# One more GpSimd drain between the last gathers and the last scatters of a graph layer

**Profiler page.** How to read it: one execution, slowest core, us unless ns; L and a number is a source line. 1 busy time by engine, 2 the same in 40 slices (tenths; PEclk the granted TensorE clock), 3 DMA queues, 4 the chain that set the end, 5 groups by cost and what they waited for, 6 DMA issues and landing times. The chain is left out here.

```text
span 3140.7 us, 33715 instructions
## 1 busy us (share of the span) xinstructions
PE 2100.9 (67%) x7292; PEld 1330.2 (42%) x7292; DVE 2225.6 (71%) x5465; ACT 1901.3 (61%) x6229; POOL 2077.3 (66%) x1989
## 2 busy tenths in 40 slices
PE   6900355555554546666666200899999999999999
PEld 4700233333333334444444100465555555655565
DVE  6883699999998887888887245576666666766522
ACT  2400588888886767777777133666666656666532
POOL 2417777777777777777773477777777777777300
PEclk9955576667775566676766655999999999999999
DMA  7510899999999999999997366666666666666400
GB/s 233 156 28 3 283 372 376 381 373 374 371 377 364 371 343 331 334 330 343 332 334 255 96 226 225 200 217 217 206 212 214 212 201 212 220 212 207 144 21 13
DMA packets 242217, 779.03 MB, mean 248 GB/s; under 512 B 69153, under 2 KB 117110, under 8 KB 215358
## 3 DMA queue, kind: packets, MB, share of 16 engines
q0 software_dynamic: 124960, 364.74, 36.3%
q1 hardware_dynamic: 100142, 398.00, 33.7%
q10 hardware_dynamic: 16911, 14.14, 1.8%
HBM read 399.48 MB, written 378.12 MB: 248 GB/s over the span
## 5 line engine op out<-in xcount | busy, mean ns | idle before, releaser
L1815 POOL DMA_INDIRECT e_rows<-scratch_table,k_src x1664 | 1728.4, 1039 | 523.1 <-issue 353.2
L1948 ACT ACTIVATE e_rows<-e_rows 128x64 f32<-128x64 f32 (+1 forms) x4160 | 1193.6, 371 | 3.4
L1925 DVE SCALAR_TENSOR_TENSOR e_ring<-e_ring,k_same,e_rows 128x520 f32<-128x520 f32 (+1 forms) x1560 | 965.2, 619 | 263.3 <-ACT e_rows L1948 185.5
L2351 PE MATMUL e_p_y<-e_wfo,e_h 128*121 128x256 f32 x1664 | 386.0, 386 | 29.2 <-DVE e_y L2137 28.4
L2351 PEld LDWEIGHTS e_p_y<-e_wfo,e_h 128*121 128x121 f32 x1664 | 308.7, 187 | 124.6 <-issue 62.9
L2325 PE MATMUL e_p_a<-e_xt,e_wf 128*128 128x484 f32 x832 | 358.4, 574 | 0.7 <-ACT e_xt L2279 0.7
L2337 PE MATMUL e_p_b<-e_h,e_wf 128*128 128x484 f32 x832 | 357.3, 572 | 0.0
L2264 ACT ACTIVATE e_h<-e_p_a,e_shift,e_scale 128x484 f32<-128x484 f32 x208 | 154.7, 751 | 223.4 <-PE e_p_a L2325 223.2
L1020 PE MATMUL e_p_kv<-e_wkv,nd_feat 128*121 128x512 f32 x208 | 185.7, 1044 | 117.2 <-DVE nd_feat L923 117.0
L2137 DVE SCALAR_TENSOR_TENSOR e_y<-e_p_y,e_w,e_y 121x256 f32<-121x256 f32 x416 | 180.7, 475 | 100.8 <-PE e_p_y L2351 100.8
L1894 DVE TENSOR_TENSOR e_rows<-e_rows,e_shared 128x4096 f32<-128x4096 f32 x52 | 229.7, 4417 | 19.7 <-ACT e_rows L1941 19.4
(11 more groups left out here) (423 smaller groups left out, 3407.9 us busy)
## 6 DMA issues: line engine op xcount, KB each, us to landing
scratch_rows_a<-e_ring SPq DMA_DIRECT2D x104, 2112.0 KB
scratch_rows_b<-e_ring SPq DMA_DIRECT2D x104, 1032.0 KB
e_rows<-scratch_table,k_src POOLq DMA_INDIRECT x1664
scratch_table<-na_frow ACTq DMA_DIRECT2D x52, 245.8 KB
scratch_table<-nd_feat SPq DMA_DIRECT2D x52, 124.8 KB
na_x<-in_x SPq DMA_DIRECT2D x13, 484.0 KB
e_wkv<-in_x SPq DMA_DIRECT2D x52, 121.0 KB
scratch_res<-e_wkv SPq DMA_DIRECT2D x52, 121.0 KB
```

The source lines that it names most:

```text
L1815: nc.gpsimd.indirect_dma_start(out=rows[:, n % B, g, :], out_offset=None, in_=table, in_offset=bass.IndirectOffsetOnAxis(ap=k.src[:, n * G ...
L1925: nc.vector.scalar_tensor_tensor(ring[:, i, j - c0, 0:W + H], prev, k.same[:, n * G + j:n * G + j + 1], rows[:, rb, j, 0:W + H], ALU.mult, ...
L1948: last = nc.scalar.activation(rows[:, rb, j, at], rows[:, rb, j, at], ACT.Copy, scale=rows[:, rb, j, W + h:W + h + 1])
L2351: last = nc.tensor.matmul(self.p_y[bank][0:BK, i * D:(i + 1) * D], self.h2[:, e % 2, kt, v:v + BK], self.wfo[:, e, kt, :], start=kt == 0, ...
```

**Old kernel.**

| what | value |
|---|---|
| time, median of 3 runs | 3142.18 us (3139.91 to 3144.47) |
| time of the profiled execution | 3142.47 us |
| its span in the profile | 3140.7 us |
| TensorE busy | 2100.9 us (67%) |
| VectorE busy | 2225.6 us (71%) |
| ScalarE busy | 1901.3 us (61%) |
| GpSimd busy | 2077.3 us (66%), 1989 instructions |
| span of layer one's edge pass | about 310 to 1776 us |
| span of layer two's edge pass | about 1776 us to the end |

**Computes.**

```python
def gat_conv(x, W, attn_l, attn_r, src, dst, n_nodes):
    feat = (x @ W).reshape(n_nodes, H, D)
    el = jnp.einsum('nhd,hd->nh', feat, attn_l)
    er = jnp.einsum('nhd,hd->nh', feat, attn_r)
    e = jax.nn.leaky_relu(el[src] + er[dst], NEG_SLOPE)
    m = jax.ops.segment_max(e, dst, num_segments=n_nodes)
    ex = jnp.exp(e - m[dst])
    denom = jax.ops.segment_sum(ex, dst, num_segments=n_nodes)
    alpha = ex / denom[dst]
    out = jax.ops.segment_sum(alpha[:, :, None] * feat[src], dst, num_segments=n_nodes)
    return out.reshape(n_nodes, H * D)
...
def _L0_gnn_ref(h, ...):
    x = gat_conv(h, W1, attn_l1, attn_r1, src, dst, n)    # 8 heads of 64
    x = jax.nn.elu(x)
    return gat_conv(x, W2, attn_l2, attn_r2, src, dst, n)  # 1 head of 256
...
xn = _layernorm(x, axis=-1)
x = x + _L0_gnn_ref(xn, ...) + _L0_mix_ref(xn[None], ...)[0]   # _L0_mix_ref: linear attention
x = x + _L0_ffn_ref(_layernorm(x, axis=-1)[None], ...)[0]      # eight experts, two hidden layers each
```

**Modification.** One instruction is added to GpSimd's stream: a drain, behind the last four gathers of node rows and ahead of the last four scatters of layer one. The barrier at L110 at the end of the scope already has a drain on each engine; it stays, as does all else.

```diff
@@ -1314,6 +1314,7 @@
             self.scatter(pool, i)
         for i in self.LAST:
             self.gather(pool, i)
+        pool.drain()
         for i in self.LAST:
             self.scatter(pool, i)
         pool.wait_ge(self.scattered, 16 * NB)
```

**Estimate beforehand.** At layer one's end nothing overlaps and GpSimd's barrier drain holds every engine. Hiding its 7.66 us, less 0.3 us left, saves about 7.3 us: 3142.2 less 7.3 is 3134.9 us, range 3132.8 to 3142.8 us.

**Effect.** Change in run time: -0.24%.

The changed kernel takes 3134.29 us (median of 15 runs, 3130.68 to 3139.05), the kernel before 3143.44 us beside it (15 runs, 3137.22 to 3145.51). The ratio is 0.9976, 95% interval 0.9968 to 0.9983: 0.24% faster. The profiled execution of the changed kernel took 3133.86 us, with a span of 3132.0 us.

What follows compares the result with a forecast made beforehand.

Steps and rivals of the forecast that it cites:

- The barrier's drain is alone on the path: At layer one's end, GpSimd's drain in the first barrier runs alone from 1766.8 us for 7.66 us, holding every engine.
- A drain of 7.66 us fits into the hole of 9.6 us: GpSimd idles from the last gather's end, 1745.4 us, to ScalarE's release, 1755.0 us; the drain fits with 1.9 us spare.
- Four scatters leave little for the final drain, 0.3 us: In layer one's final barrier, if cost piles up, 0.3 us remains, estimated from 4.4 us for some 50 indirect DMAs.
- The cost isn't simply in proportion: Four drains at scope ends took 4.4 to 7.7 us, whether some 50 or some 900 indirect DMAs stood before them.
- The strongest way to the other side: Any indirect DMA between makes each drain cost 4.4 to 7.7 us; final stays 7.66, time 3142 to 3143; within 0.2%: 0.45.
- 7.3 us saved, 3134.9 us: Final drain's 7.66 us less 0.3, about 7.3 us, carried through layer two: 3142.2 less 7.3 is 3134.9 us.

**Why the prediction was right.**

The main cause of the measured gain is that the drain of the barrier at layer one's end, on which every engine waits, fell from 7.657 to 0.376 us, because only four indirect DMAs were left between it and the new drain, which ran while GpSimd was waiting anyway. The way from the last scatter to layer two's first gather shrank from 12.11 to 4.84 us, by 7.27 us, and the time of the whole fell by 9.2 us (ratio 0.9976, interval 0.9968 to 0.9983, that is 5 to 10 us).

- *The barrier's drain is alone on the path.* Right. Before, it ran from 1766.8 us for 7.66 us, in which no engine has a busy row, and layer two, which starts behind it, kept its length (1364.17 us before, 1364.06 us after), so what was saved there came through to the end.
- *A drain of 7.66 us fits into the hole of 9.6 us between the last gather and ScalarE's release.* Right. The new drain ended 7.4 us behind the last gather's end, 2.3 us ahead of the end of ScalarE's copy, and the first scatter's idle time stayed (10.46 us before, 10.55 us after). That the hole is what pays was shown by moving the drain: ahead of the four gathers, where GpSimd idles only 3.75 us, it held the gathers back by 4.2 us, and the layer's end was shorter by 2.9 us in the trace where the change saves 7.1 us over the same stretch (in time 3138.74 us against 3141.71 us, a difference whose interval just reaches zero); behind the scatters, with 1.3 us to hide in, the trace has 1.1 us less and the time no gain (3142.31 us against 3141.71 us), though the barrier's drain was then down to 0.047 us.
- *Four scatters leave little for the final drain, 0.3 us.* Right in kind, a little low: 0.376 us. With drains set in an earlier pass after 0, 1, 2, 4, 8, 16 and 22 indirect DMAs the drain took 0.034 to 1.834 us on a straight line of 0.08 to 0.09 us for each. The distance in time from the last drain plays no part: after some 60 us without an indirect DMA it took 0.034 us.
- *The cost isn't simply in proportion, since some 50 indirect DMAs and some 900 gave 4.4 to 7.7 us.* Half right. For DMAs that have landed it is in proportion up to 53 at least (4.377 us) and has a ceiling: 7.644 us after 400 and 7.657 us after 964, with five drains added in layer one's loop and without. What the prediction didn't see is that the longest of the four drains, 7.737 us, stands behind 52 indirect DMAs and the shortest, 4.377 us, behind 53. The long one is called before the last gather is made, and ends 6.4 us behind that gather; the short one begins when all have landed. That this is what makes them differ was not tested. The estimate of 0.3 us took the slope from the 4.4 us, the one that was fit for it; that this was the right one of the two wasn't argued.
- *The strongest way to the other side, that each drain costs its 4 to 8 us again once any indirect DMA stands between.* Wrong: the drains after 1 to 8 such DMAs took 0.13 to 0.71 us.
- *7.3 us saved, 3134.9 us.* The time was 3134.29 us. That the two times agree to 0.6 us is partly luck, since the kernel before measured 3143.44 us in the comparison and not the 3142.18 us that the sum began with; the measured difference of the medians is 9.2 us and not 7.3. The size of the saving is confirmed by the trace: 7.27 us at the place of the change.

The Trainium skill, page "VectorE: DVE Perf Modes", section "The DRAIN you can't avoid", puts the boilerplate drains of a program's preamble and postamble at a constant 12 ns or so on all five engines. The drains here belong to the kernel's own barriers. Where nothing stands ahead of them, in the second barrier, four engines are of that order (SyncE 7 ns, TensorE 13, ScalarE 14, VectorE 19), but GpSimd's took 34 to 52 ns after no indirect DMA, and 7657 ns after a layer of them: the figure can't be carried over to GpSimd's barrier drain.

Left open: what GpSimd does in those 0.08 us for each DMA, what sets the ceiling, and whether the cost goes by the DMA or by the rows it moves, since nearly all of these DMAs move 121 or 128 rows. The page "DMA: Bandwidth & Descriptors" of the Trainium skill, section "SWDGE vs HWDGE vs iDMA", says that GpSimd's own software builds the descriptors of its DMAs in rings; bookkeeping on such rings would go with a cost by the DMA and a ceiling, but no run here shows it. Not settled either is a drain that is called while DMAs are in flight. Behind GpSimd's last indirect DMA it ended 7.0 to 7.7 us later in the three places tried at layer one's end, 3.8 us later at the end of layer two, and 6.4 us later behind the 52 gathers of the node pass.

**What to carry to other kernels.**

Look at the sequencer's rows, not only at the busy ones, where a stage ends: a gap between two stages that no engine fills may be one engine's drain in the barrier. On GpSimd such a drain cost 0.08 us for each landed indirect DMA since the last one, up to 7.6 us, so it can be paid ahead of time where GpSimd waits for another engine for longer than that, with few indirect DMAs left behind it. Outside such a hole it was no gain (behind the scatters) or a loss (5 to 6 us for each of five in the loop, by one run).

**What the runs showed of the hardware.**

- GpSimd's drain cost 0.034 us after no indirect DMA, then 0.08 to 0.09 us for each (0.127 us after 1, 0.691 after 8, 1.834 after 22, 4.377 after 53), where it began behind their landing. Gathers and scatters counted alike (0.707 us after four of each, 0.691 after eight scatters), and 60 us without an indirect DMA added nothing.
- It has a ceiling of 7.64 to 7.66 us, met with 400 and with 964 indirect DMAs; where between 53 and 400 it is reached was not measured.
- The row of a drain on GpSimd's sequencer can begin while earlier DMAs are still being made (11.07 us by its row, 7.4 us behind the last gather), so what it holds up is read from the end of the instruction before it.
- A drain called while gathers were in flight did not keep to the line: 6.4 us behind the last gather after 52, 3.8 us after some 900, and 4.3 to 9.4 us for the five in the loop.
